# Layer 3 of a graph network kernel: gathered tiles turned by TensorE transposes instead of identity products, no columns copied by ScalarE, and a later load of x^T

### What does this kernel compute?

```python
# h (12500, 96), src, dst (212500,), drop_mask (212500, 96)
def _L3_gnn_ref(h, Wm1, bm1, Wm2, bm2, Wu1, bu1, Wu2, bu2, drop_mask, src, dst):
    e = jnp.concatenate([h[src], h[dst]], axis=-1)
    e = jax.nn.relu(e @ Wm1 + bm1) @ Wm2 + bm2
    e = e * drop_mask
    m = jax.ops.segment_sum(e, dst, num_segments=n)
    z = jnp.concatenate([h, m], axis=-1)
    h_new = jax.nn.relu(z @ Wu1 + bu1) @ Wu2 + bu2
    return h_new
# each layer l: x = layernorm(x + layer_l(x)); layers 0 to 2 also gather x[src]
# (or a function of it) and sum the messages by dst
```

### What was edited?

In layer 3 all 16 groups of a lap are now fetched in full by GpSimd into the 8 rotating slots; the copies of columns, their product with Wm1a and the loads of their lists are gone from that layer (layers 0 to 2 keep them). The four products with the identity that turn a group's gathered tiles get the flag that makes them transposes; they still add to the bank that the dst rows' product began. The fill of the aggregate from x before layers 0 to 2 is cut in fifths, of which ScalarE takes two and VectorE three, where it was halves. The load of x^T is issued once the two dst lists have landed, where it was the first thing that ScalarE's queue issued.

```diff
-        def copied(g):
-
-            return g.slot(LAP) == LAP - 1
-
-        def gat_slot(g):
-            return SLOTS if copied(g) else g.slot(SLOTS)
+        def copied(g, l):
+
+            return l < 3 and g.slot(LAP) == LAP - 1
+
+        def gat_slot(g, l):
+            return SLOTS if copied(g, l) else g.slot(SLOTS)
...
-            if copied(g):
+            if copied(g, l):
                 return lap_value(g, l, 16 * (J - COPIED))
             if g.slot(SLOTS) == SLOTS - 1:
-                return lap_value(g, l, 16 * J)
+                return lap_value(g, l, 16 * J) if l < 3 else g.uses(SLOTS).value(16 * J, 16 * J * (3 * LAPS + 1))
             return slot_value(g, l, 16 * J)
...
-                        if g.slot(LAP) == 4 and g.within(G):
+                        if l < 3 and g.slot(LAP) == 4 and g.within(G):
                             load_list(l, g)
...
-                gather(table, q, g.slot(LAP), gathered[q], COPIED if copied(g) else 0)
+                gather(table, q, g.slot(LAP), gathered[q], COPIED if copied(g, l) else 0)
...
-                        if l == 3 and g.within(G) and copied(g):
-                            b, rs = g.slot(2), g.slot(ROWSLOTS)
-                            wait_copied(l, g)
-                            if COPIED == J:
-                                pe.matmul(ps[4 + b][0:D, :], wt("Wm1a"), cols[0:D, :],
-                                          start=True, stop=False).then_inc(cols_used, 1)
-                            pe.wait_ge(hotT_ready, g.value(1, 1))
-                            mm = pe.matmul(ps[4 + b][0:D, :], bwin[:, rs, :], hotT[:, b, :],
-                                           start=COPIED < J, stop=COPIED == J)
-                            if COPIED < J:
-                                pe.matmul(ps[4 + b][0:D, 0:COPIED * P], wt("Wm1a"), cols[0:D, :],
-                                          start=False, stop=False).then_inc(cols_used, 1)
-                                pe.wait_ge(gathered[SLOTS], gathered_value(g, l))
-                                for j in range(COPIED, J):
-                                    mm = pe.matmul(ps[4 + b][0:D, j * P:(j + 1) * P],
-                                                   gat[:, SLOTS, j * D:(j + 1) * D], ident[:, :],
-                                                   start=False, stop=(j == J - 1))
-                            mm.then_inc(pre_ready, 1)
-                        elif l == 3 and g.within(G):
+                        if l == 3 and g.within(G):
                             b, rs = g.slot(2), g.slot(ROWSLOTS)
                             pe.wait_ge(gathered[g.slot(SLOTS)], gathered_value(g, l))
                             pe.wait_ge(hotT_ready, g.value(1, 1))
...
                                                gat[:, g.slot(SLOTS), j * D:(j + 1) * D], ident[:, :],
-                                               start=False, stop=(j == J - 1))
+                                               start=False, stop=(j == J - 1), is_transpose=True)
                             mm.then_inc(pre_ready, 1)
...
+            act.wait_ge(dst_loaded, 32)
             act.dma_start(nodes_a[:, 0:NP], a["xT"]).then_inc(x_loaded, 16)
...
-                    for piece in range(2):
-                        at = slice(piece * (NP // 4), (piece + 1) * (NP // 4))
+                    for piece in range(2):
+                        at = slice(piece * (NP // 5), (piece + 1) * (NP // 5))
                         ins = act.activation(AGG[l][:, at], XT[l][:, at], ACT.Identity,
...
-                        if g.within(G):
+                        if l < 3 and g.within(G):
                             copy_columns(l, g)
-                            if l < 3 and g.slot(LAP) == COPY_STEPS:
+                            if g.slot(LAP) == COPY_STEPS:
                                 write_rows(l, g)
...
-                    for piece in range(2, 4):
-                        at = slice(piece * (NP // 4), (piece + 1) * (NP // 4))
+                    for piece in range(2, 5):
+                        at = slice(piece * (NP // 5), (piece + 1) * (NP // 5))
```

More of the change, by code:

```diff
@@ L524, in gather_group @@
             def gather_group(l, table, g, early=False):
-                q = gat_slot(g)
-                if copied(g) and COPIED == J:
+                q = gat_slot(g, l)
+                if copied(g, l) and COPIED == J:
                     return
@@ L699, in _ @@
                             if l == 2:
-                                q = gat_slot(g)
-                                if not copied(g) or COPIED < J:
+                                q = gat_slot(g, l)
+                                if not copied(g, l) or COPIED < J:
                                     pe.wait_ge(gathered[q], gathered_value(g, l))
-                                if copied(g):
+                                if copied(g, l):
                                     pe.wait_ge(rows_made, lap_value(g, l))
@@ L1116, in _ @@
                             build_hot(l, s)
-                            to = gat_slot(s)
-                            if l < 2 and (not copied(s) or COPIED < J):
+                            to = gat_slot(s, l)
+                            if l < 2 and (not copied(s, l) or COPIED < J):
                                 dve.wait_ge(gathered[to], gathered_value(s, l))
-                            if l < 2 and copied(s):
+                            if l < 2 and copied(s, l):
                                 dve.wait_ge(rows_made, lap_value(s, l))
@@ L1149, in _ @@
                             node_chunk(l, c, stage)
-                        if ACT_QUADS < QUADS and s.within(G):
+                        if ACT_QUADS < QUADS and l < 3 and s.within(G):
                             copy_columns(l, s)
```

### Where does the old version spend its time?

One profiled execution on the slowest core, in us unless ns is written; L12 is line 12 of the kernel. 1 busy time (PEld: TensorE's weight loads), 2 busy tenths in 40 slices (PEclk: granted clock), 3 DMA queues, 4 the chain that ended last, 5 costly groups with the idle time before them and its releaser, 6 DMA issues.

```text
span 8855.8 us, 164932 instructions
## 1 busy us (share of the span) xinstructions
PE 5592.6 (63%) x25938; PEld 4442.9 (50%) x25938; DVE 2253.4 (25%) x6702; ACT 4139.9 (47%) x28115; POOL 6293.4 (71%) x6565
## 2 busy tenths in 40 slices
PE   6777777777333333333333333333599999999999
PEld 5666666666233333333223333323477777777666
DVE  2222222224222222222111111111423222223333
ACT  4555555555354444444444444444445343335454
POOL 7777777775777777777677777777567555556776
PEclk9999999999999999999999999999957555558787
DMA  3222222221233333333111111111234332224343
GB/s 84 53 53 54 54 53 54 53 53 57 78 80 81 81 80 81 81 81 81 44 41 40 40 40 40 40 40 40 70 99 112 85 86 81 82 82 110 103 113 95
DMA packets 477338, 614.65 MB, mean 69 GB/s; under 512 B 210328, under 2 KB 332953, under 8 KB 476441
## 3 DMA queue, kind: packets, MB, share of 16 engines
q0 software_dynamic: 206336, 317.34, 15.2%
q1 hardware_dynamic: 270193, 286.46, 10.9%
q10 hardware_dynamic: 112, 4.92, 0.2%
HBM read 583.57 MB, written 24.58 MB: 69 GB/s over the span
## 4 chain that ended last, share of the span: by engine, by line
POOL 52%; PE 23%; issue 19%; DMA 2%; ACT 1%; DVE 1%; POOLq 1%; ACTq 1%; DVEq 0%; SPq 0%
POOL gat L519 52%; PE ps L596 6%; PE ps L688 6%; PE ps L686 5%; PE ps L589 4%; ACT cols L836 1%; DMA gat<-tab_h,idx 1%; ACTq L831 0%; PE ps L749 0%; PE ps L621 0%; PE ps L614 0%; POOLq L533 0%; DMA drow<-in_dst_cols 0%; PE ps L615 0%; DVE st L1002 0%
## 5 line engine op out<-in xcount | busy, mean ns | idle before, releaser
L589 PE MATMUL ps<-hot,msg 128*96 128x64 f32 x9984 | 1744.1, 350 | 1277.7 <-DVE msg L1128 993.3
L589 PEld LDWEIGHTS ps<-hot,msg 128*96 128x96 f32 x9984 | 1594.0, 259 | 1484.5 <-issue 1123.4
L519 POOL DMA_INDIRECT gat<-tab_a,idx x1612 | 1549.2, 961 | 860.6 <-issue 436.9
L836 ACT ACTIVATE cols<-nodes_b 96x1 f32 x13312 | 1650.9, 194 | 776.3 <-issue 718.2
L836 ACT ACTIVATE cols<-nodes_a 96x1 f32 x13312 | 1665.6, 194 | 710.7 <-issue 698.7
L519 POOL DMA_INDIRECT gat<-tab_h,idx x1612 | 1600.5, 993 | 501.4 <-issue 482.4
L519 POOL DMA_INDIRECT gat<-in_x,idx x1612 | 1552.5, 963 | 508.7 <-issue 490.3
L519 POOL DMA_INDIRECT gat<-tab_x,idx x1612 | 1526.3, 947 | 514.3 <-issue 490.3
L589 PE MATMUL ps<-hot,gat 128*96 128x64 f32 x3328 | 634.7, 372 | 1158.6 <-DMA gat<-tab_x,idx 1156.2
L589 PEld LDWEIGHTS ps<-hot,gat 128*96 128x96 f32 x3328 | 568.8, 275 | 1252.7 <-issue 1126.8
L596 PE MATMUL ps<-w,attr 33*128 33x96 f32 x3328 | 840.0, 431 | 52.8 <-issue 52.8
(11 more groups left out here) (115 smaller groups left out, 3011.7 us busy)
## 6 DMA issues: line engine op xcount, KB each, us to landing
attr<-in_attr SPq DMA_DIRECT2D x832, 192.0 KB
drow<-in_dst_rows SPq DMA_DIRECT2D x416, 128.0 KB
attr<-in_attr0T SPq DMA_DIRECT2D x416, 64.0 KB
gat<-in_x,idx POOLq DMA_INDIRECT x1612
gat<-tab_h,idx POOLq DMA_INDIRECT x1612
gat<-tab_x,idx POOLq DMA_INDIRECT x1612
gat<-tab_a,idx POOLq DMA_INDIRECT x1612
bwin<-tab_b SPq DMA_DIRECT2D x416, 24.0 KB
```

The source lines that it names most:

```text
L519: pool.indirect_dma_start(out=gat[:, to, j * D:(j + 1) * D], out_offset=None, in_=table, in_offset=bass.IndirectOffsetOnAxis(ap=idx[:, ind ...
L589: mm = pe.matmul(ps[b][0:D, 0:WIN], lhs[:, j * D:(j + 1) * D], hot[:, g.slot(4), j * WIN:(j + 1) * WIN], start=(j == 0), stop=(j == J - 1))
L836: ins = act.activation(cols[0:D, column(place):column(place) + 1], XT[l][:, bass.ds(node, 1)], ACT.Identity)
```

### How fast was the old version?

| | us |
|---|---|
| measured, median of 3 | 9018.33 |
| measured, lowest to highest | 8847.55 to 9106.2 |
| the profiled execution's own time | 8857.71 |
| its span | 8855.8 |
| TensorE busy | 5592.6 |
| ScalarE busy | 4139.9 |
| GpSimd busy | 6293.4 |
| VectorE busy | 2253.4 |

### What was expected?

TensorE was taken to bound layer 3 at the lower clock, GpSimd at full; 6.05 and 5.0 us evened to about 5.4 us a group, 2,250 us for the layer. Between 8,520 and 8,950 us, nearer the first: 8,650 us, range 8,520 to 8,810.

### What happened to the run time?

Run time went up by 2.6%.

| | us |
|---|---|
| after, median of 4 | 9032.31 |
| after, lowest to highest | 9028.52 to 9041.85 |
| before, median of 4 beside it | 8932.94 |
| before, lowest to highest | 8831.98 to 9106.2 |
| ratio of time, 95% interval | 1.026 (1.0198 to 1.0322) |

The ratio leaves out the runs of before that took over 1.5% more than its quickest, which are mostly those with the lower mean clock. Over all runs here the medians differ by 1.1%. Before was also run beside the experiments: over all its 31 runs (8,613.24 to 9,214.69 us) the median is 8,886.88 us, and the median after is 1.6% above it.

A forecast was written before the change was run, and what follows sets the result against it.

The forecast's parts named there:

- TensorE sets the pace at the lower clock: Layer 3 at granted clock 0.53: TensorE busy 395 of 400 us, GpSimd 212; 6.78 us between dst products.
- Four transposes take an estimated 0.9 us at half clock for 1.81 us: Layer 3, each group: 4 transpose records replace 8 identity-product records, cutting TensorE's pace from 6.8 to about 5.9 us.
- The node MLP's share: Layer 3 at the lower clock: it lifts TensorE's pace from about 5.9 to about 6.05 us a group.
- all the layer at half clock: Case for layer 3: clock stays half throughout, 6.05 us a group, about 8,950 us in all.
- Two thirds of the layer still at the lower clock, or fewer if the lighter load frees it: Layer 3's clock mix: two thirds at lower clock gives about 2,250 us; a freed clock gives 8,520 us in all.
- 6.05 and 5.0 us a group evened out to 5.4: Layer 3: the 8 slots even out TensorE's and GpSimd's paces to about 5.4 us a group, 2,250 us.
- GpSimd's floor of 5.0 us a group: Layer 3: 64 gathers a lap for 62 raise GpSimd's floor to 5.0 us a group, 2,080 us for the layer.
- ScalarE's copies mostly off the path: Layer 3: the ScalarE copies that the change removes were mostly off the path; no size given.
- The start and the fills, 10 us or less: Kernel start: the later x^T load and the fill in fifths move the start and fills by 10 us or less.
- The strongest way to slower: Layer 3: adding transposes cost as products, half clock throughout, about 7.0 us a group, near 9,330 us; slower by over 2%: 0.03.

### Why was the prediction wrong?

The prediction said 8,650 us (8,520 to 8,810) and faster; the change took 9,032.31 us, slower by a ratio of 1.026 (1.0198 to 1.0322). The main cause: the four identity products of a group are what brought TensorE's clock back up in layer 3, mostly where they stood beside the node MLP's wide products. Transposes in their place don't bring it up. The granted clock in the layer fell from a mean of 0.66 to 0.50, which is 1.2 GHz from the layer's start to its end. With the transpose flag alone put on the kernel before, it took 9,040.59 us at a clock of 0.50; with the flag alone taken off the changed kernel, it took 8,689.51 us at 0.67. So neither the dropped copies nor the later load of x^T is needed for the loss.

- **TensorE sets the pace at the lower clock**: right. It is busy in 397.29 of 400 us after, and GpSimd in 244.94.
- **Four transposes take an estimated 0.9 us at half clock for 1.81 us**: right. They take 0.88 us, and a group 5.84 us for 6.78 us. Adding to the bank that a product began costs them next to nothing: with identity products left in the last four groups of each lap, four transposes in the others take 0.48 us where the clock is full, against 0.44 us for the ones in layer 2 of the kernel before that start their own bank.
- **The node MLP's share**: undersized. It was put at 0.15 us a group; a lap of 100.38 us less 16 groups of 5.84 us leaves 6.9 us, 0.43 us a group. That is 0.28 us times 416, about 115 us (25 us of it given back, as the group itself takes 5.84 us and not 5.9), and is why the branch "all the layer at half clock" was priced at 8,950 us and came in at 9,032 us.
- **Two thirds of the layer still at the lower clock, or fewer if the lighter load frees it**: this is the step that failed. It took the share of time at each clock as a given that a change leaves alone or that less work improves. The trace of before had the sign the other way round: the clock rose where identity products ran, and fell at waits. Eleven of its 20 rises in the layer end a stretch of 20 us or more at half clock, and ten of those stand 9 to 10 or 17.5 to 19 us after a lap's first MLP product; 14 of its falls come in or just behind a wait of 2.7 to 3.1 us for ScalarE. The Trainium skill, in "TensorE: Matmul & The Clock Gate", section "Part 4: PE-mode transpose", says of transposes, measured there in bf16, that the full clock "doesn't engage" for transpose mode, as it isn't counted as busy in the same way. The trace agrees that transposes don't bring the clock up, with 0.50 for all of the layer. It doesn't hold that they can't run at full clock: in the run with identity products in the last four groups of each lap, four transposes took 0.48 us in the stretches at full clock and 0.88 us in the others. The runs add that leaving the transposes out altogether also gives 0.50 (8,722.69 us), so the loss is the products' absence, whatever stands in their place.
- **6.05 and 5.0 us a group evened out to 5.4**: two thirds of the time at one and a third at the other give 5.7 us, so the 5.4 rested on an evening out by the 8 slots that no row priced. It was right in kind. In the run with products in the last four groups the clock was 0.68, so about 64% of the time went at half; GpSimd kept on filling slots in it, and the layer took 2,190 us, 5.3 us a group, where its two paces of 6.27 us (5.84 and 0.43) and 5.0 us would give at least 5.8.
- **GpSimd's floor of 5.0 us a group**: right as a floor, and never reached, since GpSimd stood idle for 530.9 us until TensorE was done with the transposes of a group. In the run with identity products in only the last four groups of each lap it nearly was: 84 us a lap against 80, 8,569.09 us in all.
- **ScalarE's copies mostly off the path**: hardly tested by the time, but they were not without effect. With them in the kernel TensorE waited 2.7 to 3.1 us for ScalarE in 14 places, all at full clock, and the clock fell at each; without them there is no such wait. Without them and with products the clock still fell, at waits of 1.2 to 2.1 us, nearly all for gathers, as TensorE had caught up with GpSimd. The changed kernel without the flag, so with the copies gone and the products kept, took 8,689.51 us, a ratio of 0.9938 (0.9877 to 1.0) to before: a small gain at most by the ratio, more by the median of before's 13 runs beside it, 8,905.2 us.
- **The start and the fills, 10 us or less**: right. VectorE's prologue ends 2.3 us earlier (the fill of the aggregate starts at 50.42 us for 52.73 us). The dst lists landed at 10.4 us for 34.0 us, but the bounds worked out from them then took their round trip through DRAM while x^T was under way, and most of the gain was given back. Layer 3 begins within 1 us of where it did. Timeline of the start, before and then after:

```profile
34.12 2.29 DVE L927 TENSOR_REDUCE hi<-attr 104x4 f32<-104x2048 int32 x1 [34.00 <-DMA drow<-in_dst_cols]
...
38.95 0.34 SPq L404 DMA_DIRECT2D bounds_dram<-lo  x1
...
41.21 0.35 SPq L409 DMA_DIRECT2D first_bc<-bounds_dram  x1
```

```profile
10.49 2.29 DVE L911 TENSOR_REDUCE hi<-attr 104x4 f32<-104x2048 int32 x1 [10.37 <-DMA drow<-in_dst_cols]
...
15.33 0.34 SPq L404 DMA_DIRECT2D bounds_dram<-lo  x1
...
39.15 0.35 SPq L409 DMA_DIRECT2D first_bc<-bounds_dram  x1
```

The issue of the first bounds' store and of their load are 2.3 us apart before, and 23.8 us after: the load behind a small store was issued only at 39.15 us, when the 4.92 MB of x^T were in (its last packet ended at 36.7 us). What held the store up was not tested.

- **The strongest way to slower** was named as transposes that cost as much as products, at half clock throughout. The second half of it came true and the first didn't; half clock alone was enough. The kernel before took 93.3 us a lap on average and 115.3 us in a lap wholly at half clock, so it lived off its stretches at full clock; the changed one takes 100.38 us in every lap.

### What carries over to other kernels?

Where TensorE paces a stage and its granted clock is mixed, the time is decided by what raises and drops the clock, so a cheaper instruction has to be priced at the clock that the new mix will be granted, and with the instructions ahead of each rise read first. Products that look wasteful can be what holds the clock: taking them out of every group cost 2.6%, and putting a quarter of them back, around the places in the lap where most of the rises had been, gave 8,569.09 us, the best median of the study. A kernel whose runs spread by several per cent while its granted clock spreads with them has its clock as a hidden term of the sum.

### What did the runs show of the hardware that was not expected?

- The same number of identity products gave 8,569.09 us in the last four groups of the lap, beside the node MLP's products, and 9,070.73 us in groups 4 to 7: their place decided, not how many there were in the lap. Why was not measured; 11 of the 15 rises of the first came behind the MLP's products, and 4 came 1.2 to 1.4 us ahead of them.
- TensorE busy in 99% of the time did not bring the clock up by itself: 0.50 for 2,400 us with 2,380.03 us busy.
- The kernel's spread goes with its clock. Of the kernel before, one run with a mean clock of 0.938 took 8,613.24 us, one with 0.909 took 8,842.12 us and one with 0.882 took 9,053.52 us. With the clock constant at half in layer 3 the spread is gone: 9,028.52 to 9,041.85 us after. One of those four runs had a mean clock of 0.625 over the kernel, for 0.855 in the others, and took 9,028.52 us. The difference of 0.23 is nearly half of the span at half clock for full, an estimate from the means, and must lie ahead of layer 3, which is at half in the others already. It cost nothing there. The kernel without the turns has one such run too, 0.629 for 0.867, at 8,723.32 us among 8,718.44 to 8,726.06 us.
